# Reordering the load queue in the K phase of a two-layer AdaLN/FFN kernel: rows of tiles 3 and 4 ahead of a block and two weight quarters, a store behind them

## The diff under test

The order of the issues on the SyncE queue is changed, nothing else. The rows of tile 3 move ahead of the raw block 0, and their picked kinds ahead of W_base's quarter 1; the rows and kinds of tile 4 move ahead of the quarters 2 and 3; the store of the kinds, with the wait for the kinds in front of it, moves behind quarter 3. The loads of tiles 5 to 8 still follow the wait for that store.

```
@@ sync(sp) of the setup stage
         load_rows(2)
         load_picked_w(2)
         load_two(kf, "w_base_t", 0, wbase_in)
+        load_rows(3)
         sp.dma_start(f_["blk_raw"][:], left_block(t, 0)).then_inc(f_["raw_loaded"], 16)
+        load_picked_w(3)
         load_two(kf, "w_base_t", 1, wbase_in)
+        sp.dma_start(v["v_x"][:, 0, :], bass.AP(t["x"].tensor, 4 * P * HID, [[HID, P], [1, HID]])
+                     ).then_inc(v["x_loaded"][0], 16)
+        load_picked_w(4)
+        load_two(kf, "w_base_t", 2, wbase_in)
+        load_two(kf, "w_base_t", 3, wbase_in)
         sp.wait_ge(s["w_kinds_ready"], 2)
         sp.dma_start(t["w_kinds"].rearrange("n c k d -> c n k d"), f(w_kinds[:])
                      ).then_inc(g["w_stored"], 16)
-        load_rows(3)
-        load_picked_w(3)
-        load_two(kf, "w_base_t", 2, wbase_in)
-        sp.dma_start(v["v_x"][:, 0, :], bass.AP(t["x"].tensor, 4 * P * HID, [[HID, P], [1, HID]])
-                     ).then_inc(v["x_loaded"][0], 16)
-        load_picked_w(4)
-        load_two(kf, "w_base_t", 3, wbase_in)
         sp.wait_ge(f_["blo_ready"], 1)
         sp.dma_start(f_["blk_raw"][:], left_block(t, P * HID)).then_inc(f_["raw_loaded"], 16)
         sp.wait_ge(g["w_stored"], 16)
         for n in range(5, 9):
             var_load(sp, t, g, v, n, slot_of(n))
```

## What the kernel has to compute

```
def _L0_cond_ref(x, weights, condition):
    W = weights[condition]                       # 16 kinds of 64 x 64, one picked per sample
    return jnp.einsum('bct,bcd->bdt', x, W)

# _L0_ffn_ref: query, router scores, top 8 of 256 slots, softmax over them, a value product,
# and a gate that uses the variance of each row of hidden_states:
    var = jnp.var(h, axis=-1)
    log_var = jnp.log1p(var)
    norm_var = log_var / (jnp.mean(log_var) + 1e-06)      # the mean runs over all 8192 rows

def _L1_cond_ref(x, adapter_ids, base_weight, base_bias, lora_A_w, lora_B_w):
    result = jnp.einsum('bsd,od->bso', x, base_weight) + base_bias
    h = jnp.einsum('bsd,brd->bsr', x, lora_A_w[adapter_ids])
    return result + jnp.einsum('bsr,bor->bso', h, lora_B_w[adapter_ids])

# _L1_ffn_ref: x @ W_base.T + b_base + 0.5 * (sum over experts of a Fourier transform of x @ enc.T @ w.T)

x = x + _L0_ffn_ref(_L0_cond_ref(x, L0_cond_weights, itok_B_0_15), ...)
x = x + _L1_ffn_ref(_L1_cond_ref(x, itok_B_6_15, ...), W_base, b_base, enc0, enc1, ...)
```

## Where the time went without the edit

| what | value |
|---|---|
| median of 3 runs (lowest to highest) | 1557.77 us (1557.37 to 1563.2) |
| profiled execution, its span | 1556.96 us, 1555.1 us |
| TensorE busy over the span | 1505.8 us (97%) |
| TensorE busy in 20 to 33, 33 to 45, 45 to 84 us | 9.87 of 13, 8.36 of 12, 31.21 of 39 us |
| TensorE busy in 84 to 200, 200 to 400, 400 to 1500 us | 105.91 of 116, 192.10 of 200, 1100.00 of 1100 us |
| granted TensorE clock in 20 to 33, 33 to 45, 45 to 84 us (share of full) | 1.00, 0.86, 1.00 |
| DMA in 20 to 33, 33 to 45, 45 to 84 us | 330, 368, 188 GB/s |

### Profiler output for the unedited kernel

The page is one execution under the profiler, slowest core; times in us unless marked ns, Lnnn a source line. Parts: engine busy times, 40 slices in busy tenths (PEclk is TensorE's granted clock), DMA queues, the critical chain, the costliest instruction groups (busy, mean ns, idle before and its releaser), DMA issues.

```text
span 1555.1 us, 27462 instructions
## 1 busy us (share of the span) xinstructions
PE 1505.8 (97%) x7676; PEld 940.8 (60%) x7676; DVE 867.4 (56%) x2598; ACT 790.0 (51%) x1675; POOL 354.7 (23%) x212
## 2 busy tenths in 40 slices
PE   5897999989999999999999999999999999999998
PEld 3676777655555555555555555655555656555554
DVE  5664777775555555555555555555555555555554
ACT  4575666644444444444444444444444444444443
POOL 4664666311111111111111111111111111111110
PEclk9998999999999999999999999999999999999999
DMA  9586556253233333333333333333232222333321
GB/s 300 194 292 217 179 187 186 71 135 90 91 91 89 89 90 92 91 90 91 93 94 97 90 90 92 97 95 90 89 89 89 89 89 89 89 89 89 90 74 53
DMA packets 160937, 175.98 MB, mean 113 GB/s; under 512 B 104851, under 2 KB 123238, under 8 KB 160785
## 3 DMA queue, kind: packets, MB, share of 16 engines
q1 hardware_dynamic: 156118, 161.56, 34.5%
q10 hardware_dynamic: 4795, 14.15, 2.7%
HBM read 135.97 MB, written 39.32 MB: 113 GB/s over the span
## 4 chain that ended last, share of the span: by engine, by line
PE 82%; POOL 7%; issue 6%; DVE 3%; DMA 1%; ACT 1%; SPq 1%; ACTq 0%; POOLq 0%; DVEq 0%
PE pair L1384 42%; PE pair L86 7%; PE pair L87 7%; POOL v_lo L246 7%; PE pair L88 7%; PE pair L1346 7%; PE pair L1354 6%; PE pair L1320 2%; PE pair L1406 1%; PE pair L1405 1%; PE pair L1413 1%; DMA v_x<-in_x 1%; PE pair L1335 1%; DVE m_lo L1440 1%; PE pair L1325 0%
## 5 line engine op out<-in xcount | busy, mean ns | idle before, releaser
L1384 PE MATMUL pair<-m_hi,t_x_hi 128*128 128x512 f16 x1024 | 306.4, 381 | 1.1 <-DVE m_lo L1440 1.1
L1384 PE MATMUL pair<-m_hi,t_x_lo 128*128 128x512 f16 x1024 | 305.0, 379 | 0.0
L1384 PE MATMUL pair<-m_lo,t_x_hi 128*128 128x512 f16 x1024 | 305.0, 379 | 0.0
L1221 POOL TENSOR_TENSOR t_narrow<-t_a_raw,t_narrow 128x256 f16<-128x256 f32 x64 | 43.9, 686 | 1046.7 <-ACT t_x_hi L1108 1046.7
L246 POOL TENSOR_TENSOR v_lo<-v_x,v_hi 128x1024 fp32r<-128x1024 f32 x64 | 154.8, 2421 | 101.0 <-ACT v_hi L240 100.6
L1384 PEld LDWEIGHTS pair<-m_hi,t_x_lo 128*128 128x128 f16 x1024 | 100.3, 98 | 121.2 <-issue 0.6
L1384 PEld LDWEIGHTS pair<-m_lo,t_x_hi 128*128 128x128 f16 x1024 | 100.2, 98 | 121.1 <-issue 0.6
L86 PE MATMUL pair<-t_narrow,t_x_hi 128*128 128x352 f16 x512 | 160.1, 313 | 0.1
L87 PE MATMUL pair<-t_narrow,t_x_hi 128*128 128x352 f16 x512 | 160.2, 313 | 0.0
L88 PE MATMUL pair<-t_narrow,t_x_lo 128*128 128x352 f16 x512 | 160.0, 313 | 0.0
L1175 ACT COPY t_out_sb<-pair 128x1024 f32<-128x1024 f32 x64 | 64.9, 1014 | 169.4 <-PE pair L1354 169.4
(11 more groups left out here) (252 smaller groups left out, 2838.0 us busy)
## 6 DMA issues: line engine op xcount, KB each, us to landing
v_x<-in_x SPq DMA_DIRECT2D x64, 512.0 KB, 3.6
t_xt<-in_x_t SPq DMA_DIRECT2D x64, 512.0 KB, 3.2
out<-t_out_sb SPq DMA_DIRECT2D x64, 512.0 KB, 2.7
t_rhs_b<-bk_hi SPq DMA_DIRECT2D x256, 64.0 KB, 2.3
t_a_raw<-in_lora_a SPq DMA_DIRECT2D x128, 64.0 KB, 2.8
t_bd<-w_kinds SPq DMA_DIRECT2D x128, 64.0 KB, 2.3
t_rhs_c<-bk_lo SPq DMA_DIRECT2D x128, 64.0 KB, 2.2
blk_raw<-in_left_blocks ACTq DMA_DIRECT2D x10, 512.0 KB, 4.3
```

Source lines behind the costliest of these rows:

```text
L1384: last = pe.matmul(pm_ps[:, c], lhs, m[:, k, c], start=a, stop=z)
```

## Forecast, written ahead of the run

The prediction took a chain through the engines, waiting for the rows of tile 3, to bound the K phase: 1557.8 - 2.75 = 1555.0 us, with about as much to win as to lose beyond that; range 1552 to 1559 us.

## On the chip

Change in run time: -0.24%.

The changed kernel takes 1555.32 us (median of 18 runs, 1553.77 to 1559.51), the kernel before 1558.84 us (median of 18 runs beside it). The ratio is 0.9976, with a 95% interval from 0.9968 to 0.9985: about 3.7 us faster (1558.84 x 0.0024; the two medians differ by 3.52 us), a real gain and under half a per cent. The profiled execution has a span of 1552.2 us, against 1555.1 us.

What follows compares the result with a forecast made beforehand.

Steps and rivals of the forecast that it cites:

- The chain through the engines is the bound, and the rows of tile 3 stand in it: K phase: ScalarE idles 2.75 us until the rows of tile 3 land; issuing them earlier removes that wait, 2.75 us.
- nothing is busy throughout: K phase, where the change acts: no unit is busy all the time; a chain through the engines bounds it.
- The raw block, now half a megabyte later, still comes in time: Raw block load behind the rows of tile 3: expected to land before ScalarE takes it at 29.94 us.
- The later stages only start earlier: Stages after the K phase: the shift is kept to the end, with no instruction and no byte removed.
- The late store takes back up to 0.7 us through tile 5: Tile 5 load, waiting for the store: begins 4 to 5 us later, lands about 45 to 46 us; costs up to 0.7 us.
- A further microsecond may come if TensorE keeps its full clock: TensorE in the K phase: less idle time may keep its clock full (0.86 granted from 33 to 45 us).
- The strongest way to the other side: SyncE queue stalls on small picked loads; quarter 1 and tile 5 some microseconds late each; 1561 us. Chance of slower: 0.03.

## Afterwards

### Why the prediction was right

The prediction said that the kernel would be 2.75 us faster, 1555.0 us, because ScalarE no longer waits for the rows of variance tile 3. The changed kernel took 1555.32 us, with a ratio to the kernel before of 0.9976 (0.9968 to 0.9985). That the two times lie 0.3 us apart is partly luck: the forecast started from 1557.77 us, while the kernel before took 1558.84 us beside the changed one, so the measured gain is some 3.5 to 3.7 us.

The main cause is that wait. It was 2.75 us before and is gone after. With the rows of tile 3 alone issued earlier the kernel took 1556.03 us (ratio 0.9986, 0.9976 to 0.9996), with the store alone moved behind the weights 1554.54 us (ratio 0.9979, 0.9970 to 0.9988), and both traces lack the wait; with only the rows of tile 4 moved the wait stayed and the time was 1559.28 us, no gain (ratio 1.0005, 0.9994 to 1.0016). With these rows issued one weight quarter later than before the wait was 6.74 us, 3.99 us longer, the K phase 3.97 us longer, and the time 1561.72 us (ratio 1.0023, 1.0012 to 1.0034). So a microsecond at tile 3 is about a microsecond at the end of the K phase. The K phase is measured here, and below, from the start of ScalarE's split of K chunk 0 into a high and a low part to that of chunk 7.

The steps of the prediction:

- *The chain through the engines is the bound, and the rows of tile 3 stand in it.* Right. Counted from the split of chunk 0, TensorE started tile 3 2.81 us earlier after the change (6.50 us against 9.31 us). But that nothing is busy throughout is not so for the transfers: the mean busy share of the DMA engines was 0.93 from 20 to 33 us before the change, and from 33 to 45 us they were full (1.04 in the profile). So the change could only trade one transfer's place for another's, and it pays because the weights that now come later have slack and the rows of tile 3 had none.
- *The raw block, now half a megabyte later, still comes in time.* Right: ScalarE took it without a wait, right behind the split of chunk 0.
- *The later stages only start earlier.* As far as can be seen, right: from the split of chunk 7 to the end it was 1488.5 us before and 1488.8 us after. In the traces of the five other orders it was 1489.1 to 1491.3 us, so a change of one or two microseconds in this part could not be told here.
- *The late store takes back up to 0.7 us through tile 5.* Wrong: it takes back nothing. Tile 5's load did start 5.8 us later, and ScalarE did wait 2.55 us for it. But GpSimd had its low part ready at 50.75 us, and TensorE came to it at 50.99 us. With the rows of tile 5 loaded ahead of the store that wait was gone and the K phase was as long as in the changed kernel (35.04 us, 35.02 us). The slack that was left is 0.24 us in the changed kernel's trace (timelines of GpSimd and TensorE):

```profile
48.35 2.40 POOL L246 TENSOR_TENSOR v_lo<-v_x,v_hi 128x1024 fp32r<-128x1024 f32 x1 [2.00 <-ACT v_hi L240]
...
50.99 0.40 PE L86 MATMUL pair<-v_hi,v_w 128*128 128x512 f32 x1
```

- *A further microsecond may come if TensorE keeps its full clock.* It came and went. In the kernel before, the product of tile 3 ran at the lower of the two levels (granted clock 0.50 from 38 to 41 us), after TensorE had waited 3.49 us. Its second to fourth piece (timeline of TensorE, start us and duration us):

```profile
38.89 0.63 PE L87 MATMUL pair<-v_lo,v_w 128*128 128x512 f32 x1
39.31 0.63 PE L88 MATMUL pair<-v_hi,v_w 128*128 128x512 f32 x1
39.74 0.63 PE L86 MATMUL pair<-v_hi,v_w 128*128 128x512 f32 x1
```

After the change it ran at full clock, and the product of tile 4 at the lower level:

```profile
35.26 0.40 PE L87 MATMUL pair<-v_lo,v_w 128*128 128x512 f32 x1
35.49 0.39 PE L88 MATMUL pair<-v_hi,v_w 128*128 128x512 f32 x1
...
45.16 0.69 PE L86 MATMUL pair<-v_hi,v_w 128*128 128x512 f32 x1 [3.02 <-POOL v_lo L246]
45.66 0.63 PE L87 MATMUL pair<-v_lo,v_w 128*128 128x512 f32 x1
46.08 0.63 PE L88 MATMUL pair<-v_hi,v_w 128*128 128x512 f32 x1
46.51 0.63 PE L86 MATMUL pair<-v_hi,v_w 128*128 128x512 f32 x1
```

The step from one product to the next is 0.43 us there (46.51 - 46.08) and 0.23 us at full clock (35.49 - 35.26). The Trainium skill ("TensorE: Matmul & The Clock Gate", section "Wait — 56ns, not 53.3ns?") has 426.7 ns from start to start for 512 columns at 1.2 GHz and 215.7 ns at 2.4 GHz. The trace agrees with the first and lies slightly above the second.

The lead over the kernel before, again from the split of chunk 0, shows both: 2.81 us when TensorE starts tile 3, 4.07 us at the statistics of tile 3, 2.92 us at those of tile 4. The gain of 1.26 us at tile 3 was paid back with 1.15 us at tile 4; that the two nearly cancel is luck. The statistics of the tiles 3 and 4, before and then after (timelines of VectorE):

```profile
41.26 0.70 DVE L268 BATCH_NORM_STATS2 v_stats<-pair 128x6 f32<-128x512 f32 x1 [2.46 <-PE pair L88]
...
51.52 0.70 DVE L268 BATCH_NORM_STATS2 v_stats<-pair 128x6 f32<-128x512 f32 x1 [4.24 <-PE pair L88]
```

```profile
36.62 0.70 DVE L268 BATCH_NORM_STATS2 v_stats<-pair 128x6 f32<-128x512 f32 x1
...
48.03 0.70 DVE L268 BATCH_NORM_STATS2 v_stats<-pair 128x6 f32<-128x512 f32 x1 [5.39 <-PE pair L88]
```

- *The last 0.4 us of the lead.* The prediction didn't see this term. The lead goes from 2.92 us to 2.54 us in one instruction, VectorE's split of the raw block 1, which took 1.81 us before and 2.18 us after. Lines of before and then of after (timelines of VectorE and GpSimd):

```profile
61.83 2.40 POOL L246 TENSOR_TENSOR v_lo<-v_x,v_hi 128x1024 fp32r<-128x1024 f32 x1
63.51 1.81 DVE L582 TENSOR_TENSOR blk_lo<-blk_raw,blk_hi 128x1024 fp32r<-128x1024 f32 x1
```

```profile
58.73 2.40 POOL L246 TENSOR_TENSOR v_lo<-v_x,v_hi 128x1024 fp32r<-128x1024 f32 x1 [0.47 <-ACT v_hi L240]
60.03 2.18 DVE L582 TENSOR_TENSOR blk_lo<-blk_raw,blk_hi 128x1024 fp32r<-128x1024 f32 x1
```

In both, VectorE ends 1.1 us after GpSimd's subtraction ends (64.23 and 65.32 us before, 61.13 and 62.21 us after): it starts while GpSimd is at work and gets through only then. The same split of the raw block 0, with GpSimd idle, took 1.21 us. With the store alone moved the overlap was longer still and the split took 2.52 us, and it ended 1.1 us after GpSimd there too (61.30 and 62.38 us), as in the traces of the four other orders (1.08 or 1.09 us each). The Trainium skill ("SBUF — State Buffer", section "SBUF: two separate sides") calls the port pair that VectorE and GpSimd share an exclusive lock, held for the whole instruction by the one that starts first, where VectorE's instruction has two inputs in SBUF and GpSimd's reads SBUF. The ends in all seven traces agree with that.

The strongest way to the other side, a stall of the queue on the small picked loads with quarter 1 late, didn't come. Quarter 1 was issued at 23.96 us instead of 20.81 us, and its sums on VectorE started at 34.16 us, without a wait.

Between the profiled gain in the K phase (2.54 us) and the measured one (about 3.7 us; by the interval 2.3 to 5.0 us) no difference can be claimed: from trace to trace the start of the phase varies by 1.1 us and the part behind it by 2.7 us.

### What to carry to other kernels

In a phase that is bound by a chain of engines, look for the transfer that the chain waits for and put it ahead of what is needed later; expect that wait as the gain, here 2.75 us, of which 2.54 us were left at the end of the phase. When a change has several moves, try each alone: here two moves were two ways to take away the same wait, either of them alone took it away, and a third showed no gain. A wait that appears on an engine after a change is no loss by itself; compare when the consumer behind it starts.

### What the runs showed of the hardware

- The SyncE queue was mostly slow to take the next load behind the store. The store of the kinds has 1 KB pieces, and the issue behind it took long in the kernel before (3.17 us for a half-megabyte load that took 0.47 us elsewhere), with the rows of tile 3 alone moved (3.38 us for two small loads that took 1.40 us elsewhere), and in the changed kernel (1.97 us). With the store alone moved it did not: the same block load behind it took 0.35 us. With the store last, everything ahead of it was issued by 29 us; before, quarter 3 went out only at 34.45 us. What holds an issue up, the number of pieces or how much is still under way, was not tested.
- An idle time of about 3 us of TensorE was followed by the lower clock in one kernel and not in another: in the changed kernel after 3.02 us (above), and in the kernel before tile 4 ran at full clock after 2.95 us:

```profile
49.82 0.51 PE L86 MATMUL pair<-v_hi,v_w 128*128 128x512 f32 x1 [2.95 <-POOL v_lo L246]
50.16 0.40 PE L87 MATMUL pair<-v_lo,v_w 128*128 128x512 f32 x1
50.40 0.40 PE L88 MATMUL pair<-v_hi,v_w 128*128 128x512 f32 x1
```

  With only the rows of tile 4 moved, tile 4 ran at full clock after 3.05 us, and the product with the first block at the lower clock after only 1.28 us of idle time; in the changed kernel 1.28 us before the same product left the clock full.

  So a gain of about 1 us from the clock in one place can't be counted on in a chain with several such gaps.
- The time of one and the same kernel goes with TensorE's mean granted clock. Of the 18 runs of the changed kernel the twelve at 0.994 took 1553.77 to 1556.09 us and the two at 0.991 took 1558.75 and 1559.51 us. That spread is larger than the gain.
